# Router logits from unnormalised rows, statistics and turning by block, tables in bfloat16

## What was changed

The router's weights have the mean over the 128 features subtracted, so the logits can be taken from x itself; they are scaled by each row's reciprocal deviation afterwards. Blocks of x are turned as they are updated, five of the eight inside the last part of the attention stage before. Statistics are taken by block behind each update. ScalarE normalises all of x, in the feed-forward stages beside the routing. The tables hold bfloat16 with the group index innermost, and a repeated copy of each constant is made once on GpSimd; one of the two products of the table moves between ScalarE and VectorE. x is loaded and stored in eight blocks, the parameters come over ScalarE's queue, the fills for attention and the bias added to x come behind the routing, and the output bias of the first attention is added on GpSimd during its heads.

```diff
+        places = sb("places", [P, P, HOT], BF16)
+        starts = sb("starts", [P, HALVES, HOT], BF16)
+        number = sb("number", [P, 2 * NT], BF16)
...
-        place, half = sb("place", [P, 2 * NT]), sb("half", [P, 2 * NT])
-
-        hot_place = xnT[:].bitcast(BF16).rearrange("p (g c) -> p g c", c=P)
+        place, half = sb("place", [P, 2 * NT], BF16), sb("half", [P, 2 * NT], BF16)
+
+        hot_place = xnT[:].bitcast(BF16).rearrange("p (h c g) -> p h c g", h=HOT_CHUNKS, g=HOT)
         def hot_tables(s):
             n = s.halves
-            return (work_bf[:, 4 * NT * n:6 * NT * n].rearrange("p (g c) -> p g c", c=n),
-                    work_bf[:, 0:4 * NT * n].rearrange("p (g a c) -> p g a c", a=2, c=n))
+            return (work_bf[:, 4 * NT * n:6 * NT * n].rearrange("p (h c g) -> p h c g", c=n, g=HOT),
+                    work_bf[:, 0:4 * NT * n].rearrange("p (h a c g) -> p h a c g", a=2, c=n, g=HOT))
...
+            if s.L == 1:
+                for w in range(s.w_slots):
+                    weights(w, w)
...
-            sp.dma_start(x[:], ins["x"].rearrange("(t p) d -> p t d", p=P)).then_inc(x_in, 16)
-            small = [(consts[:], ins["consts"]), (rb[:], ins["rb"].partition_broadcast(P)),
-                     (rw[0][:], ins["rw0"]), (rw[1][:], ins["rw1"]), (lnw[:], ins["lnw"].partition_broadcast(P)),
-                     (lnb[:], ins["lnb"].partition_broadcast(P)),
-                     (ffn_bias[:], ins["ffn_bias"].partition_broadcast(P)),
-                     (trig[:], ins["trig"]), (wqkv[:], ins["wqkv"]), (bqk[:], ins["bqk"]),
-                     (bv[:], ins["bv"].partition_broadcast(P)), (bo[:], ins["bo"].partition_broadcast(P)),
-                     (wo[0][:], ins["wo0"]), (wo[1][:], ins["wo1"]), (wd[:], ins["wd"]), (wu[:], ins["wu"])]
-            for dst, src in small:
-                sp.dma_start(dst, src).then_inc(par_in, 16)
-            assert len(small) == N_SMALL
+            for j in range(NB):
+                rows = ins["x"][j * BLK:(j + 1) * BLK, :].rearrange("(t p) d -> p t d", p=P)
+                sp.dma_start(x[:, j * TPB:(j + 1) * TPB, :], rows).then_inc(gathered[j], 16)
...
-            sp.wait_ge(stage_done, len(S))
-            sp.dma_start(out.rearrange("(t p) d -> p t d", p=P), x[:]).then_inc(out_done, 16)
-            sp.wait_ge(out_done, 16)
-
-
-        def act_norm(act, s, between=None):
-
-            act.wait_ge(s.x_stats, s.k + 1)
-            for c in range(HT):
+            for j in range(NB):
+                sp.wait_ge(S[-1].x_new, NB * (len(S) - 1) + j + 1)
+                rows = out[j * BLK:(j + 1) * BLK, :].rearrange("(t p) d -> p t d", p=P)
+                sp.dma_start(rows, x[:, j * TPB:(j + 1) * TPB, :]).then_inc(out_done, 16)
+            sp.wait_ge(out_done, 16 * NB)
...
+        def act_unit(act, s, j):
+
+            for c in range(j * TPB, (j + 1) * TPB):
                 unit = nc.scalar.activation(xn[:, c, :], x[:, c, :], ACT.Identity, bias=shift[:, c:c + 1],
                                             scale=rstd[:, c:c + 1])
-                if c % TPB == TPB - 1:
-                    unit.then_inc(s.xn_act, 1)
-            for g in range(NB):
-                act.wait_ge(s.tr_done, NB * s.k + g + 1)
-                nc.scalar.copy(xnT[:, g * BLK:(g + 1) * BLK], ps[:, g % TR_BANKS, :]).then_inc(s.tr_evac, 1)
-                if between:
-                    between(g)
+            unit.then_inc(s.xn_act, 1)
+
+        def act_turned(act, s, g, bank):
+            act.wait_ge(s.tr_done, NB * s.k + g + 1)
+            nc.scalar.copy(xnT[:, g * BLK:(g + 1) * BLK], ps[:, bank, :]).then_inc(s.tr_evac, 1)
...
+            for g in range(s.turned, NB):
+                act_turned(act, s, g, 4 + g % TR_BANKS)
+                if g == HB + 1:
+                    logit_columns(0)
+            logit_columns(1)
...
+            if not zero:
+                exponentials()
+            act.wait_ge(s.x_stats, s.stats0 + 1)
+            for j in range(NB):
+                if zero and j == HB:
+                    exponentials()
+                act_unit(act, s, j)
             one, halves = hot_tables(s)
             for h in range(HOT_CHUNKS):
                 act.wait_ge(s.one_ready, HOT_CHUNKS * s.ffns + h + 1)
-                for g in range(h * 2 * NT // HOT_CHUNKS, (h + 1) * 2 * NT // HOT_CHUNKS):
-                    ins_ = nc.scalar.mul(halves[:, g, 0, :], one[:, g, :], float(g + 1))
-                ins_.then_inc(s.numbered, 1)
+                nc.scalar.activation(halves[:, h, 1, :, :], one[:, h, :, :], ACT.Identity,
+                                     scale=lane).then_inc(s.numbered, 1)
...
+            for g in range(HB):
+                act_unit(act, s, g)
+                if g:
+                    act_turned(act, s, g - 1, 6 + (g - 1) % 2)
+            act_turned(act, s, HB - 1, 6 + (HB - 1) % 2)
             if s.kind == "attn1":
                 compressed(0)
+            act.wait_ge(s.x_stats, s.stats0 + 2)
...
+                if j >= NB - EARLY:
+                    g = j - NB + EARLY
+                    act_turned(act, S[s.k + 1], g, 4 + g % TR_BANKS)
...
-        def pe_transposes(pe, s, then):
-            for g in range(NB):
-                if g < HB:
-                    pe.wait_ge(s.xn_act, HB * s.k + g + 1)
-                else:
-                    pe.wait_ge(s.xn_ready, HB * s.k + g - HB + 1)
-                if g >= TR_BANKS:
-                    pe.wait_ge(s.tr_evac, NB * s.k + g - TR_BANKS + 1)
-                for t in range(TPB):
-                    mm = nc.tensor.transpose(ps[:, g % TR_BANKS, t * P:(t + 1) * P], xn[:, g * TPB + t, :], ident)
-                mm.then_inc(s.tr_done, 1)
-                if g >= 1:
-                    then(g - 1)
-            then(NB - 1)
+        def pe_turn(pe, s, g, source, bank):
+
+            for t in range(TPB):
+                mm = nc.tensor.transpose(ps[:, bank, t * P:(t + 1) * P], source[:, g * TPB + t, :], ident)
+            mm.then_inc(s.tr_done, 1)
+
+        def pe_turn_x(pe, s, g):
+            wait_x(pe, s, g)
+            if g >= TR_BANKS:
+                pe.wait_ge(s.tr_evac, NB * s.k + g - TR_BANKS + 1)
+            pe_turn(pe, s, g, x, 4 + g % TR_BANKS)
...
+                moving = hot_tables(s)[1][:, h, :, :, :].rearrange("p a c g -> p (a c) g")
+                for g in range(HOT):
+                    mm = nc.tensor.matmul(ps[:, 5, 0:2 * s.halves], hot_place[:, h, :, g], moving[:, :, g],
+                                          start=(h == 0 and g == 0), stop=(h == HOT_CHUNKS - 1 and g == HOT - 1))
...
+                    pe_turn_x(pe, S[s.k + 1], j - NB + EARLY)
...
+                if s.kind == "attn0" and n % 2 == 1 and n // 2 < NB:
+                    t = slice(n // 2 * TPB, (n // 2 + 1) * TPB)
+                    v.tensor_tensor(x[:, t, :], x[:, t, :], bcast(bo[:], 1, TPB), ALU.add).then_inc(s.bo_added, 1)
...
+            nc.gpsimd.tensor_copy(places[:], bcast(count_up, 2, HOT)).then_inc(tables_ready, 1)
+            nc.gpsimd.tensor_copy(starts[:], bcast(half_start, 2, HOT)).then_inc(tables_ready, 1)
+            nc.gpsimd.tensor_copy(number[:], group_no).then_inc(tables_ready, 1)
...
+            def centred_router():
+
+                dve.wait_ge(rw_mean, 1)
+                v.tensor_tensor(rw[0][:], rw[0][:], ps[:, 0, 0:VM], ALU.subtract)
+                v.tensor_tensor(rw[1][:], rw[1][:], ps[:, 1, 0:VM], ALU.subtract).then_inc(c_ready, 1)
...
-            def normalise(s):
-
-                for h in range(2):
-                    for c in range(h * HT, (h + 1) * HT):
-                        ins_ = v.bn_stats(sums[:, c, :], x[:, c, :])
-                    link(ins_)
-                    done = moments(slice(h * HT, (h + 1) * HT), 1e-5, 1.0)
-                    if h == 0:
-                        done.then_inc(s.x_stats, 1)
-                link(done)
-                for c in range(HT, NT):
-                    ins_ = v.tensor_scalar(xn[:, c, :], x[:, c, :], rstd[:, c:c + 1], shift[:, c:c + 1],
-                                           ALU.mult, ALU.add)
-                    if c % TPB == TPB - 1:
-                        ins_.then_inc(s.xn_ready, 1)
+            def stats(s, j):
+                wait_x(dve, s, j)
+                for c in range(j * TPB, (j + 1) * TPB):
+                    ins_ = v.bn_stats(sums[:, c, :], x[:, c, :])
+                return ins_
+
+            def finished(s, j):
+
+                if s is None:
+                    return
+                if j % HB:
+                    stats(s, j - 1)
+                if j % HB == HB - 1:
+                    link(stats(s, j))
+                    if s.kind.startswith("attn"):
+                        moments(slice((j - HB + 1) * TPB, (j + 1) * TPB), 1e-5, 1.0).then_inc(s.x_stats, 1)
...
-                    if s.L == 0:
-                        ins_ = v.tensor_tensor(own, turned, rb_tiles, ALU.add)
-                    else:
```

(144 more changed lines are left out.)

99 lines of the change are left out of this document (51 added, 48 removed).

## The computation

```python
x = x + 0.5 * moe0(LN(x));  x = x + attn0(LN(x));  x = x + 0.5 * moe0(LN(x))
x = x + 0.5 * moe1(LN(x));  x = x + attn1(LN(x));  x = x + 0.5 * moe1(LN(x))

# moe0: logits = h @ router_w.T + router_b; top 2 of 8 experts, softmax of the two;
#       sum of w_e * (gelu(h @ w1[e].T + b1[e]) @ w2[e].T + b2[e]); + h; layernorm with weight and bias
# moe1: softmax of h @ w_router, top 2 of 8; each expert takes at most 1024 rows, in their order;
#       gelu (tanh form) between two matmuls; weighted sum; + bias
# attn0: 16 heads of 8, q and k with rotary positions, softmax(q k / sqrt(128)) v, Wo, bo
# attn1: q, k, v through 32 compressed columns, causal, Wo
```

## Baseline

| | |
|---|---|
| time, median of 3 (lowest to highest) | 2640.47 us (2640.15 to 2642.09) |
| profiled execution: its own time, its span | 2643.21 us, 2641.4 us |
| busy: PE, PEld, VectorE, ScalarE, GpSimd | 79%, 54%, 61%, 52%, 28% of the span |
| chain that ended last | PE 55%, DVE 16%, POOL 16%, issue 7%, DMA 4% |

### One profiled run, no edit

The page is one execution under the profiler, slowest core; times in us unless marked ns, Lnnn a source line. Parts: engine busy times, 40 slices in busy tenths (PEclk is TensorE's granted clock), DMA queues, the critical chain, the costliest instruction groups (busy, mean ns, idle before and its releaser), DMA issues.

```text
span 2641.4 us, 78739 instructions
## 1 busy us (share of the span) xinstructions
PE 2078.5 (79%) x32776; PEld 1438.0 (54%) x32776; DVE 1601.7 (61%) x2912; ACT 1365.0 (52%) x3028; POOL 732.7 (28%) x884
## 2 busy tenths in 40 slices
PE   1688347999999999974876148738999999993883
PEld 0577323555555555542765047714777777772773
DVE  6300498888888888866001950066777777758003
ACT  1433243777777777763432322233666666663221
POOL 0477421000000000001776137711111111100773
PEclk9799777999999999996998569965999999996997
DMA  3355512111111111102555313233111111101224
GB/s 100 120 168 169 126 48 74 33 32 32 31 33 33 33 33 31 32 6 80 184 165 146 82 28 83 68 85 98 44 45 44 45 45 45 45 24 48 74 76 121
DMA packets 146568, 185.61 MB, mean 70 GB/s; under 512 B 38433, under 2 KB 104897, under 8 KB 146113
## 3 DMA queue, kind: packets, MB, share of 16 engines
q1 hardware_dynamic: 127808, 143.14, 18.2%
q0 software_dynamic: 18432, 37.79, 5.4%
HBM read 133.66 MB, written 41.94 MB: 66 GB/s over the span
## 4 chain that ended last, share of the span: by engine, by line
PE 55%; DVE 16%; POOL 16%; issue 7%; DMA 4%; SPq 1%; ACT 1%; POOLq 0%; DVEq 0%; ACTq 0%
PE ps L807 32%; PE ps L885 14%; POOL results L954 8%; POOL work L945 7%; PE ps L714 2%; PE ps L726 2%; DMA work<-tokens_in,token_of 2%; DVE sums L1062 1%; DVE xnT L1185 1%; DVE x L1251 1%; PE ps L828 1%; DVE xn L1262 1%; DVE rowmax L1336 1%; DVE work L1181 1%; DVE xn L1257 1%
## 5 line engine op out<-in xcount | busy, mean ns | idle before, releaser
L620 ACT ACTIVATE work<-ps 128x512 f32<-128x512 f32 (+3 forms) x1792 | 909.3, 553 | 366.2 <-PE ps L807 354.6
L1336 DVE TENSOR_REDUCE rowmax<-ps 128x1 f32<-128x1024 f32 (+7 forms) x1024 | 978.7, 987 | 185.7 <-PE ps L807 173.6
L807 PE MATMUL ps<-qs,ks 128*32 128x512 bf16 (+3 forms) x7168 | 642.5, 358 | 0.1
L807 PE MATMUL ps<-ks,qs 96*32 96x512 bf16 (+3 forms) x7168 | 601.7, 365 | 11.5 <-DVE rowmax L1336 6.2
L885 PE MATMUL ps<-work,vr 128*32 128x256 f32 (+1 forms) x7424 | 601.3, 351 | 1.6 <-ACT osb L608 1.4
L945 POOL DMA_INDIRECT work<-tokens_in,token_of x288 | 279.3, 970 | 416.9 <-DVE token_of L1205 330.4
L1000 POOL TENSOR_TENSOR mp<-mf,nil 8x128 bf16<-8x128 f32 x128 | 57.2, 447 | 1153.8 <-DVE mf L1344 1153.8
L807 PEld LDWEIGHTS ps<-qs,ks 128*32 128x32 bf16 x7168 | 256.6, 96 | 122.1 <-ACT work L620 4.8
L807 PE MATMUL ps<-cbf 128*32 128x128 bf16 x4096 | 320.7, 221 | 0.0
L885 PEld LDWEIGHTS ps<-work,vr 128*32 128x32 f32 x7424 | 253.3, 109 | 113.5 <-issue 11.5
L954 POOL DMA_INDIRECT results<-work,row_of x288 | 281.2, 976 | 94.8 <-issue 84.1
(11 more groups left out here) (173 smaller groups left out, 1612.3 us busy)
## 6 DMA issues: line engine op xcount, KB each, us to landing
wts<-in_experts SPq DMA_DIRECT2D x80, 578.0 KB
qs<-q_parts SPq DMA_DIRECT2D x128, 144.0 KB
ks<-k_parts SPq DMA_DIRECT2D x384, 48.0 KB
work<-results SPq DMA_DIRECT2D x64, 256.0 KB, 5.1
tokens_in<-xn SPq DMA_DIRECT2D x8, 1024.0 KB, 5.1
wts<-in_experts SPq DMA_DIRECT2D x16, 512.0 KB
q_parts<-parts SPq DMA_DIRECT2D x48, 128.0 KB, 2.4
k_parts<-parts SPq DMA_DIRECT2D x48, 128.0 KB, 2.4
```

The source lines that it names most:

```text
L620: nc.scalar.activation(ws[:, kt, hf * BLK + lo:(hf + 1) * BLK], ps[:, g % 3, lo:BLK], ACT.Exp, scale=s.scale).then_inc(s.exp_done, 1)
L807: mm = nc.tensor.matmul(ps[own, bank, c0:c1], weights[:, own], moving, start=start, stop=stop, skip_group_check=True)
L1336: return v.tensor_reduce(rowmax[:, (r + 2) % RING, q:q + 1], wide, AX.X, ALU.max)
```

## On the chip

New time over old: 0.9718, so faster.

The changed kernel takes 2567.26 us (median of four, 2561.46 to 2571.0) against 2641.15 us: a ratio of 0.9718, with a 95% interval of 0.9699 to 0.9737. That is 74 us less, where 98 were forecast, and 2.3 us outside the range given. The execution that the trace shows was the quickest of the four; where the others spent 5 to 10 us more is not shown.

The account below looks back on a forecast made before the run. TensorE paces the unchanged attention cores; savings at stage borders and in routing, where one engine works and others wait, should show almost fully: 37 + 14 + 23 + 6 + 18 = 98 us, giving 2542 us, range 2518 to 2565.

Parts of the forecast that it names:

- the start: Before the first logits: statistics and turning under the load bring them from 50.3 to near 27 us, 23 saved.
- the five borders and the end: Between the six stages and after the last update: 37 us saved into feed-forward, 14 into attention, 6 by storing only the last block.
- the borders into attention: Two borders: VectorE loses 4 us of normalisation, TensorE turns earlier, first rotary product about 7 us sooner; 14 us saved together.
- The tables: Routing tables in four feed-forward stages: two-byte operands of unit step at near twice VectorE's rate; 18 us counted as saved.
- the 24: VectorE's saving on the routing tables: some 1.5 us a quarter, 6 in each of four stages, before TensorE's strided reads.
- the feared slower outcome: Attention cores lose over 98 us by a lower granted clock or GpSimd's additions holding up the heads: about 2650 us, chance 0.02.

## Afterwards

### Why the prediction was wrong

The measured outcome first. The kernel went from 2641 to 2567 us mainly because the router no longer waits for normalised rows: with that wait put back, and statistics by block kept, it took 2616.4 us, 46 to 49 us more. Putting the wait back also means that no block of x is turned inside attention. Statistics and turning by block are the smaller part: with the statistics taken behind the last update, as before, and no block turned inside attention either, it took 2588.9 us, 19 to 22 us more, and only 5.8 us of that lay behind the two attentions, so the wait itself is worth over 40. The two numbers overlap there and don't add up. What the block-wise load and the store at the end gave was read from the trace and not run alone.

- **The start and the borders: right in kind, somewhat low in size.** The prediction took 23 us at the start, for statistics and turning under the load, and the first logits came at 27.8 instead of 50.3 us. The size came out, the account only in part. Turning does not run under the load: the first block is turned at 18.9 us, when the parameters have landed. With the wait for normalised rows put back the first logits came at 37.1 us, so 9.4 of the 22.5 us are that wait. And about 8 us are the fills for attention, which the prediction did not name: VectorE made them before the first statistics, and now makes them behind the routing. In the chain of the kernel before:

```profile
22.31 3.48 DVE ks L1035
26.26 1.78 DVE qs L1036
28.64 3.20 DVE sums L1062 x16
```

  For the five borders and the end the prediction took 57 us; the traces have 77. Half of the difference is at the borders into attention (14 forecast, 23.7 traced). It comes from the second, compressed attention, 19.1 us where 7 were forecast; the first gave 4.7. In the second the first half of x is normalised and turned, and its compression begun, while VectorE still updates the last block; with the statistics taken behind the last update this way was 13.1 us longer, where the traces of three kernels not changed there have 3.4 to 3.9. In the changed kernel's timeline:

```profile
1704.19 2.30 DVE L1338 SCALAR_TENSOR_TENSOR x<-work,pw,x 128x128 f32<-128x128 f32 x8
1704.40 3.62 PE L833 MATMUL ps<-xnT,wd 128*32 128x512 f32 x4
```

- **The tables: the step that failed.** The prediction counted 18 us saved by two-byte tables. It had VectorE's part right: the two comparisons of a quarter of a stage's tables took 0.82 and 1.22 us instead of 1.49 and 2.28. The Trainium skill, "VectorE: DVE Perf Modes", section "The perf-mode tier table", gives 1224 ns for such an operation on 2048 two-byte elements and 2293 ns on four-byte ones; the traces agree, with 1215 and 2284 ns. The prediction also named what could undo it, that TensorE now reads the tables with a step of sixteen elements and might halve its rate. But it took only 6 us off the 24 for this, and held that most of the 24, not more, would be lost. The rate was halved: 64 matmuls took 19.1 us instead of 9.3, at the same granted clock of 0.50. TensorE thereby became slower than VectorE, which has a stage's tables written in about 10.5 us, and the way from logits to row list took 6.9 us more than before over the four stages, a miss of 25 us. The streamed operand is the cause: with its columns side by side 16 matmuls took 2.35 us, with the weights side by side instead 4.79 us, with neither about 4.8 us (a quarter of the 19.1). With the tables of before put back the traced stretch from logits to row list shortened by 6.0 us, and the time, 2564.7 us, could not be told from the changed kernel's. As TensorE reads them here, the two-byte tables earned nothing.

- **What the prediction left out.** It took the bias addition to all of x out of the way to the logits and gave it no price where it went, behind the row list. That addition takes VectorE 4.41 us, just when GpSimd issues the first gathers; the second gather took 4.07 us instead of 0.96, and the first expert matmul came 3 us later in every feed-forward stage than with the addition elsewhere. With the addition moved to where VectorE waits for the table matmuls, the gather took 0.96 us and the kernel 2553.6 us, 14 to 19 us less. The Trainium skill, "SBUF — State Buffer", section "Who interferes with whom", says that a VectorE instruction with two SBUF inputs contends with a GpSimd instruction that reads SBUF, and of such contention that the one that issues first keeps the shared ports for its whole instruction while the other is blocked. For the second gather the spans agree: in the third feed-forward stage the addition ends at 1512.74 and the gather at 1513.57. For the first gather they don't show it: it ran from 1508.18 to 1509.20, the addition began at 1508.33, and both took what they take apart (1.02 and 4.4 us).

- **The rest.** Of 10.9 us lost between row list and last scatter, that collision accounts for 6.1 us in the two stages with 128 columns, where the way from row list to first expert matmul grew from 7.2 and 7.3 us to 10.3 and 10.2. In the other two it is no longer than before (10.4 us each, 10.8 and 10.6 before); without the collision it was 7.5 and 7.4, so there the collision took back a gain. Why the loops behind the first matmul then lost another 2.7, 1.2, 0.7 and 0.8 us is open.

- **The sum.** 98 forecast, less 25 for the tables, less 11 behind the row list, plus 20 for the borders and the end, is the 82 us of the traced execution; the median shows 74. The traced execution was the quickest, and in the traces of three kernels edited elsewhere the ways into attention alone are 5 to 7 us longer. That the borders gave more than forecast was luck for the total: without it the traced gain would have been about 62 us. The attention cores did not suffer: from first row maximum to last division it is 739.8 us before and 738.8 after in the first one, 540.9 and 541.6 in the second, so the feared slower outcome had no ground.

### What to carry to other kernels

When a layout is changed to make one engine faster, price every other reader and writer of that tile before counting the gain: here a table with the group index innermost, read by TensorE with a step of sixteen elements, helped VectorE by 1.6 us a quarter of a stage's tables and cost TensorE 2.5. An operation moved "off the path" should be placed where its engine idles and its neighbours do too: the same 4.4 us addition cost nothing that the trace shows under the table matmuls, and 3 us a stage a little later. Serial work between stages on one engine is worth removing before it is made faster: taking the logits from unnormalised rows gave more than the statistics by block did.

### What the hardware showed that was not expected

- TensorE streaming a two-byte operand with a step of 16 elements (32 bytes) took 0.298 us a matmul of 160 columns, against 0.145 with unit step, both at the 1.2 GHz level. The same step in the weights lengthened a weight load by about 20 ns (147 against 125 with the streamed operand stepped, 164 against 145 with it at unit step), but not the matmuls: 16 took 4.8 us with the streamed operand stepped and 2.3 with it at unit step, whichever step the weights had. The streamed operand alone decided.
- Writing two-byte elements with a large step was very slow on both engines: 9.25 us for 2048 elements with a step of 128 and 5.8 us for 1280 with a step of 160 on VectorE, 6.0 us for the latter on ScalarE (while VectorE wrote the same way), 4.5 to 4.7 ns an element, where reading and writing with unit step took 0.82 to 1.36 us for 1280. The Trainium skill, "SBUF — State Buffer", section "Door 1: The DMA port swizzle", says that consecutive accesses to one 16-byte line of SBUF run at full bandwidth and that each access that crosses to a new line pays a penalty. The traces agree in direction for TensorE's streamed reads, for writes by VectorE and ScalarE, and, by 20 ns a load, for the weight loads; the sizes are the measurement's.
